# Edge sort of a four-layer graph network: where ranks are worked out, and where the clear of the edge records is waited for

**Profiler page.** The page is one execution under the profiler, slowest core; times in us unless marked ns, Lnnn a source line. Parts: engine busy times, 40 slices in busy tenths (PEclk is TensorE's granted clock), DMA queues, the critical chain, the costliest instruction groups (busy, mean ns, idle before and its releaser), DMA issues. The chain is left out here.

```text
span 8894.0 us, 144327 instructions
## 1 busy us (share of the span) xinstructions
PE 6657.3 (75%) x32672; PEld 4295.6 (48%) x32672; DVE 5276.8 (59%) x15904; ACT 2526.1 (28%) x5657; POOL 3779.4 (42%) x4332
## 2 busy tenths in 40 slices
PE   3656666628999999999985666665888876888787
PEld 3545555524555555555544555554333333555554
DVE  5942222217888888888887999997010013444443
ACT  0100000003333333333332444443000002444443
POOL 0028888844777777777750000000000003666664
PEclk9965555557999999999996555555999977878787
DMA  4002222263332333223331444445767663444445
GB/s 145 0 13 41 41 41 41 42 36 101 86 86 84 85 86 86 84 85 86 86 64 57 135 135 134 134 134 195 319 272 289 272 185 71 113 108 113 109 113 73
DMA packets 1110310, 974.07 MB, mean 110 GB/s; under 512 B 472217, under 2 KB 995754, under 8 KB 1088609
## 3 DMA queue, kind: packets, MB, share of 16 engines
q1 hardware_dynamic: 891617, 668.16, 25.0%
q0 software_dynamic: 122880, 258.93, 12.1%
q10 hardware_dynamic: 95744, 46.16, 1.8%
HBM read 715.81 MB, written 256.22 MB: 109 GB/s over the span
## 5 line engine op out<-in xcount | busy, mean ns | idle before, releaser
L1828 POOL CAST kgate_idx<-meta 128x4 int32 (+1 forms) x220 | 43.2, 196 | 2904.7 <-POOLq L86 2808.3
L577 POOL DMA_INDIRECT edge_records<-place_rec,place_placei x800 | 1051.5, 1314 | 416.9 <-issue 406.2
L939 POOL DMA_INDIRECT gate_glr<-gat_gl,gate_idx x880 | 1051.4, 1195 | 236.4 <-issue 220.9
L1832 POOL DMA_INDIRECT kgate_ns<-kgat_nodes,kgate_idx x880 | 854.0, 970 | 387.7 <-issue 203.0
L1141 DVE CUSTOM_DVE_ANT_0 gate_junk<-gate_b,gate_mask 128x512 bf16<-128x512 f32 x1320 | 875.5, 689 | 129.2 <-PE gate_b L1031 128.7
L1477 PE MATMUL prop_ps<-prop_ab,prop_g 128*64 128x512 f32 (+1 forms) x3500 | 747.3, 566 | 151.2 <-DMA prop_ab<-adjacency 144.4
L1036 PE MATMUL gate_a<-gate_msg,gate_oh 128*128 128x390 f32 x1760 | 711.5, 506 | 117.6 <-DVE gate_msg L1130 117.6
L1319 DVE SCALAR_TENSOR_TENSOR adj_sum<-adj_sum,carry,adj_ps 128x256 f32<-128x256 f32 x1408 | 734.3, 522 | 0.5
L1333 PE MATMUL adj_ps<-adj_os,adj_wd 128*128 128x128 f32 x2816 | 711.3, 434 | 0.0
L1023 PE MATMUL gate_s<-gate_oht,gate_grb 128*128 128x512 f32 x1320 | 677.5, 595 | 0.0
L1280 ACT ACTIVATE adj_dist<-iota,adj_src 128x128 f32<-128x128 f32 x1408 | 449.8, 390 | 745.1 <-DVE adj_sum L1319 684.6
(11 more groups left out here) (321 smaller groups left out, 12897.4 us busy)
## 6 DMA issues: line engine op xcount, KB each, us to landing
prop_ab<-adjacency SPq DMA_DIRECT2D x169, 1600.0 KB, 7.6
adjacency<-adj_sum SPq DMA_DIRECT2D x1056, 128.0 KB, 2.1
kgate_dlrow<-kgate_dst_by_tile SPq DMA_DIRECT2D x220, 256.0 KB
adjacency<-adj_sum ACTq DMA_DIRECT2D x352, 128.0 KB, 2.0
gate_grb<-gat_gr SPq DMA_DIRECT2D x220, 192.0 KB, 2.5
sagee_rows<-adjacency SPq DMA_DIRECT2D x25, 1600.0 KB, 12.4
edge_records<-empty SPq DMA_DIRECT2D x1, 30192.0 KB, 97.8
kgate_er<-edge_records SPq DMA_DIRECT2D x220, 128.0 KB
```

Source lines behind the costliest of these rows:

```text
L577: nc.gpsimd.indirect_dma_start(out=rec_dram, out_offset=bass.IndirectOffsetOnAxis(ap=placei[:, u, j:j + 1], axis=0), in_=rec[:, u, j, :], ...
L939: nc.gpsimd.indirect_dma_start(out=glr[:, u, j, :], out_offset=None, in_=gl_dram, in_offset=bass.IndirectOffsetOnAxis(ap=idx[:, u, j:j + 1 ...
L1832: nc.gpsimd.indirect_dma_start(out=ns[:, u, j, 0:2 * F], out_offset=None, in_=nd_dram, in_offset=bass.IndirectOffsetOnAxis(ap=idx[:, u, j: ...
```

**Old kernel.**

| measure | before |
|---|---|
| median of 3 runs | 8898.0 us (8889.62 to 8919.04) |
| the profiled execution's own time / its span | 8895.75 us / 8894.0 us |
| PE (TensorE) busy | 6657.3 us (75%) |
| DVE (VectorE) busy | 5276.8 us (59%) |
| ACT (ScalarE) busy | 2526.1 us (28%) |
| POOL (GpSimd) busy | 3779.4 us (42%) |
| clear of the edge records (30192 KB), issue to landing | 97.8 us |

**Reference program.**

```python
edge_index = jnp.stack([src, dst])
h = jnp.maximum(_layernorm(x, axis=-1), 0.0)
x = x + _L0_gnn_ref(h, edge_index, W_l, W_r, att, bias)
...
x = x + _L1_gnn_ref(h, edge_index, edge_weight, W0, b0, W1, b1)
...
x = x + _L2_gnn_ref(h, src, dst, W_self, b_self, W_neigh, b_neigh, W_out, b_out)
...
x = x + _L3_gnn_ref(edge_index, h, edge_attr_64, 3125, W1_w, W1_b, W2_w, W2_b, Watt_w, Watt_b)
```

**Modification.** The ranking moves from the counting block into `place_records`, with one buffer for the key rows and comparisons in place of two. The result stays in a small tile of two slots and is added there, not kept for all edges. The wait for the clear moves from the first block to the counting block, so the block that begins `place_records` still comes behind it; the tile `empty` now lives as long. Block numbers (`dblk`, `sblk`) and the names that they are compared with become bf16, and the source's number in its block gets a tile of its own.

```diff
@@ -156,7 +156,7 @@
 @own_semaphores
 def sort_edges(nc, S, c0, k):
 
-    iota, part, ident, identb, ones = k["iota"], k["part"], k["ident"], k["identb"], k["ones"]
+    iota, iotab, part, ident, ones = k["iota"], k["iotab"], k["part"], k["ident"], k["ones"]
     rec_dram = k["rec_dram"]
     dst_in = k["dst"].rearrange("(p j) -> p j", p=EP)
     src_in = k["src"].rearrange("(p j) -> p j", p=EP)
@@ -165,33 +165,33 @@
     with ExitStack() as stack:
         c = Ctx(nc, stack)
         head = c.sb("head", [EP, EJ, META])
-        dblk = c.sb("dblk", [EP, EJ])
-        sblk = c.sb("sblk", [EP, EJ])
-        rank = c.sb("rank", [EP, EJ])
+        dblk = c.sb("dblk", [EP, EJ], BF16)
+        sblk = c.sb("sblk", [EP, EJ], BF16)
+        sloc = c.sb("src_in_block", [EP, EJ])
         before = c.sb("before", [EP, EP])
         keys_in = c.sb("keys_in", [EP, EJ])
         count = c.sb("count", [NB, NB, EJ], BF16)
         total = c.sb("total", [NB, NB, EJ])
         gbase = c.sb("gbase", [NB, 1])
 
+        empty = c.sb("empty", [P, GT, REC])
+
         s_in = S("sort_in")
         v = S("sort_prep")
+        s_empty, s_fill = S("empty_ready"), S("records_cleared")
         with ExitStack() as prep:
             q = Ctx(nc, prep)
             ints = q.sb("ints", [EP, 3, EJ], I32)
-            empty = q.sb("empty", [P, GT, REC])
-            s_empty, s_fill = S("empty_ready"), S("records_cleared")
             with nc.Block() as block:
                 @block.sync
                 def _(sp):
                     sp.dma_start(ints[:, 0, :], dst_in).then_inc(s_in, 16)
                     sp.dma_start(ints[:, 1, :], src_in).then_inc(s_in, 16)
-                    sp.dma_start(rank[:], w_in).then_inc(s_in, 16)
+                    sp.dma_start(sloc[:], w_in).then_inc(s_in, 16)
                     sp.wait_ge(s_empty, 1)
                     rows = rec_dram.rearrange("(g p t) r -> p g (t r)", p=P, t=GT)
                     one = empty[:].rearrange("p t r -> p (t r)").rearrange("p (o r) -> p o r", o=1)
                     sp.dma_start(rows, one.to_broadcast([P, NGA, GT * REC])).then_inc(s_fill, 16)
-                    sp.wait_ge(s_fill, 16)
 
                 @block.vector
                 def _(dve):
...
@@ -214,40 +214,25 @@
 
         with ExitStack() as st:
             q = Ctx(nc, st)
-            keys = q.sb("keys", [EP, 2, BC])
             od = q.sb("od", [EP, 2, BC, NB], BF16)
             os_ = q.sb("os", [EP, 2, BC, NB], BF16)
-            ranks = q.sb("ranks", [EP, 2, BC])
-            same = q.sb("same", [EP, 2, BC, EP], BF16)
-            krow = q.ps("krow", [EP, 2, BC, P])
             cps = q.ps("cps", [NB, 2, 512])
-            s_keys, s_krow, s_ranked = S("keys_copied"), S("key_rows"), S("ranked")
             s_onehot, s_counted, s_stored = S("onehots_ready"), S("counted"), S("count_stored")
             with nc.Block() as block:
+                @block.sync
+                def _(sp):
+                    sp.wait_ge(s_fill, 16)
+
                 @block.scalar
                 def _(act):
-                    def take_keys(n, u, first):
-                        if not first:
-                            act.wait_ge(s_ranked, n - 1)
-                        nc.scalar.copy(keys[:, u, :], keys_in[:, bass.ds(n * BC, BC)]).then_inc(s_keys, 1)
-
                     def store_counts(n, u, first):
                         act.wait_ge(s_counted, n + 1)
                         nc.scalar.copy(count[:, :, bass.ds(n * BC, BC)],
                                        cps[:, u, 0:BC * NB].rearrange("d (j s) -> d s j", s=NB)).then_inc(s_stored, 1)
-                    one_ahead(act, take_keys, store_counts, NBATCH)
+                    two_slots(act, store_counts, NBATCH)
 
                 @block.tensor
                 def _(pe):
-                    def key_rows(n, u, first):
-                        pe.wait_ge(s_keys, n + 1)
-                        if not first:
-                            pe.wait_ge(s_ranked, n - 1)
-                        for j in range(BC):
-                            mm = nc.tensor.matmul(krow[:, u, j, 0:EP], keys[:, u, j:j + 1].to_broadcast([EP, EP]),
-                                                  ident[0:EP, 0:EP], start=True, stop=True)
-                        mm.then_inc(s_krow, 1)
-
                     def count_keys(n, u, first):
                         pe.wait_ge(s_onehot, n + 1)
                         if not first:
@@ -256,29 +241,19 @@
                             mm = nc.tensor.matmul(cps[:, u, j * NB:(j + 1) * NB], od[:, u, j, :], os_[:, u, j, :],
                                                   start=True, stop=True)
                         mm.then_inc(s_counted, 1)
-                    one_ahead(pe, key_rows, count_keys, NBATCH)
+                    two_slots(pe, count_keys, NBATCH)
 
                 @block.vector
                 def _(dve):
                     def prepare(n, u, first):
                         if not first:
                             dve.wait_ge(s_counted, n - 1)
-                        key_onehots(nc, iota, dblk, sblk, n, od[:, u], os_[:, u]).then_inc(s_onehot, 1)
-
-                    def rank_keys(n, u, first):
-                        dve.wait_ge(s_krow, n + 1)
-                        for j in range(BC):
-                            ins = nc.vector.scalar_tensor_tensor(same[:, u, j, :], krow[:, u, j, 0:EP], keys[:, u, j:j + 1],
-                                                                 before[:], ALU.is_equal, ALU.mult,
-                                                                 accum_out=ranks[:, u, j:j + 1])
-                        ins.then_inc(s_ranked, 1)
-                        dve.wait_ge(s_ranked, n + 1)
-                        nc.vector.tensor_copy(rank[:, bass.ds(n * BC, BC)], ranks[:, u, :])
-                    one_ahead(dve, prepare, rank_keys, NBATCH)
+                        key_onehots(nc, iotab, dblk, sblk, n, od[:, u], os_[:, u]).then_inc(s_onehot, 1)
+                    two_slots(dve, prepare, NBATCH)
 
         tables(nc, k, count, total, gbase)
-        place_records(nc, k, dict(head=head, dblk=dblk, sblk=sblk, rank=rank, count=count, total=total,
-                                  gbase=gbase, src_in_block=keys_in, attr_in=attr_in))
+        place_records(nc, k, dict(head=head, dblk=dblk, sblk=sblk, count=count, total=total, keys_in=keys_in,
+                                  before=before, gbase=gbase, src_in_block=sloc, attr_in=attr_in))
 
 
 def two_slots(eng, step, n):
@@ -306,9 +281,9 @@
     use(n - 1, 1, False)
 
 
-def key_onehots(nc, iota, dblk, sblk, n, od, os_):
-
-    names = iota[0:EP, 0:NB].rearrange("p (o s) -> p o s", o=1).to_broadcast([EP, BC, NB])
+def key_onehots(nc, iotab, dblk, sblk, n, od, os_):
+
+    names = iotab[0:EP, 0:NB].rearrange("p (o s) -> p o s", o=1).to_broadcast([EP, BC, NB])
     for blk, to in ((dblk, od), (sblk, os_)):
         which = blk[:, bass.ds(n * BC, BC)].rearrange("p (j o) -> p j o", o=1).to_broadcast([EP, BC, NB])
         ins = nc.vector.tensor_tensor(to, which, names, ALU.is_equal)
@@ -459,9 +434,10 @@
 @own_semaphores
 def place_records(nc, S, k, t):
 
-    iota, identb, rec_dram, degree = k["iota"], k["identb"], k["rec_dram"], k["degree"]
-    head, dblk, sblk, rank, count, total, gbase, src_in_block, attr_in = (
-        t[n] for n in ("head", "dblk", "sblk", "rank", "count", "total", "gbase", "src_in_block", "attr_in"))
+    iota, iotab, ident, identb, rec_dram, degree = (
+        k[n] for n in ("iota", "iotab", "ident", "identb", "rec_dram", "degree"))
+    head, dblk, sblk, count, total, gbase, keys_in, before, src_in_block, attr_in = (
+        t[n] for n in ("head", "dblk", "sblk", "count", "total", "gbase", "keys_in", "before", "src_in_block", "attr_in"))
     with ExitStack() as st:
         q = Ctx(nc, st, "place_")
         od = q.sb("od", [EP, 2, BC, NB], BF16)
@@ -477,6 +453,11 @@
         wsel = q.sb("wsel", [EP, 2, BC, NB])
         hot = q.sb("hot", [EP, 2, BC, P])
         deg_ps = q.ps("deg", [P, 512])
+        keys = q.sb("keys", [EP, 2, BC])
+        ranks = q.sb("ranks", [EP, 2, BC])
+        same = q.sb("same", [EP, BC, EP], BF16)
+        krow = q.ps("krow", [EP, BC, P])
+        s_keys, s_krow, s_ranked = S("keys_copied"), S("key_rows"), S("ranked")
         s_hot, s_deg, s_local = S("src_onehots"), S("degrees"), S("src_in_block_ready")
         s_base, s_turned, s_odt, s_look, s_place = (
             S(n) for n in ("base_ready", "onehots_turned", "turned_copied", "looked_up", "place_ready"))
@@ -500,7 +481,7 @@
                 def prepare(n, u, first):
 
                     span = bass.ds(n * BC, BC)
-                    key_onehots(nc, iota, dblk, sblk, n, od[:, u], os_[:, u])
+                    key_onehots(nc, iotab, dblk, sblk, n, od[:, u], os_[:, u])
 
                     nc.vector.scalar_tensor_tensor(base[:, u].rearrange("d j s -> d s j"), total[:, :, span],
```

(26 more changed lines are left out.)

**After the run.** The kernel now needs 3.7% less time.

The changed kernel takes 8569.49 us (median of 4 runs, 8558.52 to 8575.71) against 8905.08 us (median of 4, 8889.62 to 8919.04): 335.6 us less, a ratio of 0.9626 with a 95% interval of 0.961 to 0.9642. The profiled execution took 8575.71 us, its span 8573.9 us.

A forecast was written before the change was run, and what follows sets the result against it. Serial stages ahead of the first layer were taken to bound the time saved, GpSimd's scatters to pace placing. From 8898 us, minus 328 for the earlier scan, plus 10 for the first batches, gave 8580 us, range 8555 to 8640.

The forecast's parts named there:

- Scan 328 us earlier, near 104 us: Ahead of the first layer: counting starts near 22 us, ends near 102, and the scan starts near 104, 328 us earlier.
- A counting batch was put at 0.8 us: In counting, two overlapping one-hots, eight small matmuls and one ScalarE copy take 0.8 us a batch, 80 us for 100.
- The forecast had both end together: Ahead of the scan: counting ends near 102 us, together with the clear issued at 4.1 us.
- PE in placing at 12.1 of 12.9 us a batch, narrowly inside: In placing, PE's 8.1 us a batch plus key rows at half clock, 4.0, make 12.1, under the scatters' 12.9.
- VectorE from 3.4 to 5.6 us a batch: In placing, the ranks raise VectorE from 3.4 to about 5.6 us a batch, under the scatters' 12.9.
- First batches 8 to 10 us longer: In placing, only the first batches, which wait for PE, lengthen, by 8 to 10 us together.
- Pace of the scatters unchanged: In placing, GpSimd's scatters keep 12.9 us a batch of eight, as the added PE and VectorE work fits under it.
- key rows and ranks in series with the scatters in every batch: In placing, strongest way to slower: 4.0 plus 2.2 us in every batch add 620 us, ending at 9190; slower 0.03.
- A clear that slows the counting: In counting, the clear beside it slows counting to 1.3 us a batch, giving 8630 us.

**Why the prediction was right.**

Forecast were 8580 us and a range of 8555 to 8640; measured were 8569.49 us. The direction, the main mechanism and the size held. Several figures on the way missed, as told below; the terms of the time were off by 1 to 17 us with either sign, so that a miss of only 10.5 us is in part luck.

The main cause is that the stage ahead of the scan shrank from 431.83 to 109.27 us. Before, it was a sum: the clear until 102.3 us, then 100 batches of 3.3 us on VectorE, which was busy 295 of these 329 us, 222 of them with rank comparisons. Now it is the larger of two things side by side, the clear (issued at 4.1 us, 104.7 us long) and 100 batches of 0.65 us that end at 86 us; the clear lands last, at 108.8 us. With the ranking alone put back the scan started at 350.45 us and the kernel took 8829.29 us, 259.8 us more than changed. With the wait for the clear alone put back the scan started at 168.68 us and the kernel took 8620.14 us, 50.7 us more. The removed ranking is thus the larger part, the overlap the smaller. The two are not simply added: beside the long counting the overlap is worth more, as the kernel with the ranking put back still took 77 us less than the one before (8906.36 us beside it).

Point by point:

- **Scan 328 us earlier, near 104 us.** It came 322.6 us earlier, at 109.27. Two terms were mis-sized. A counting batch was put at 0.8 us with loop and semaphores and took 0.65, so counting ended 16 us before the forecast of 102. And the clear was taken to land after 98 us as before, while it needed 104.7 with the counting beside it, 6.9 us more. The forecast had both end together; in fact the clear alone ended the stage, and VectorE idled 23.3 us. Waiting for the clear only behind the tables took the idle away: the scan started at 87.25 us and the kernel took 8553.94 us.
- **PE in placing at 12.1 of 12.9 us a batch, narrowly inside.** It was busy 9.9 us (384.95 us in 500, times 12.8). The forecast priced everything at the granted clock of 0.50, the lower level of 1.2 GHz; as PE did more, the granted clock rose to 0.58 on average, a mixture of that level and 2.4 GHz. With the key rows made twice it rose to 0.72, and the 800 scatters took 2.0 us longer in all. The step that missed is the price at a fixed clock: the margin was not narrow. The Trainium skill, "TensorE: Matmul & The Clock Gate", section "What's actually happening", says that the throttled state is the default and that activity releases it. The traces agree: in placing, 312 busy us of PE in 500 went with 0.50, 385 with 0.58 and 413 with 0.72.
- **VectorE from 3.4 to 5.6 us a batch.** Measured 5.6 (219.06 us in 500, times 12.8).
- **First batches 8 to 10 us longer.** From the start of placing to the first scatter it took 14.5 us where it took 12.0 (270.50 to 284.96, 594.49 to 606.44), 2.5 us more: the first key rows ran on PE while VectorE made its one-hots. This term was mis-sized, and made the forecast 7.5 us too slow at its 10 us.
- **Pace of the scatters unchanged.** It fell from 12.95 to 12.79 us a batch, and first to last scatter from 1293.7 to 1277.2 us. These 16.5 us were not foreseen, and are the largest error of the sum. They come with the ranks being in placing: with them put back into the counting, the scatters took 1294.0 us.

The sum up to the last scatter is 322.6 for the scan and 1.4 for tables and barriers (162.7 before, 161.2 after), less 2.5 for the first batches, and 16.5 for the scatters: 338.0 us, by the traces 1900.15 less 1562.13. The forecast had 318 and started from 8898 us, where the kernel before took 8905.08 beside the changed one. The medians differ by 335.6. The spans of the two profiled executions differ by only 320.1, since the rest of the program took 18.0 us more in the one after; the same code ranged over 35 us in six executions, so that is no effect of the change that these runs can show.

What was feared most, key rows and ranks in series with the scatters in every batch, did not come about: they stand ahead of a wait of 4.5 us a batch for landed scatters, and a second set of key rows left the 800 scatters only 2.0 us longer. A clear that slows the counting did not either: a batch took 0.65 us beside it and 0.65 us behind it.

The cast of the one-hots' inputs to bf16 had no part in the gain: one took 363 ns and had taken 367, and with the ranking put back and bf16 kept, a batch of counting took 3.3 us as before. The Trainium skill, "VectorE: DVE Perf Modes", section "What auto-detection actually checks", asks for every tensor to be 16-bit and of step 1 or -1 for the packed mode of two 16-bit values; here the block numbers are broadcast along the innermost dimension, a step of 0, and the trace agrees with the rule.

**What to carry to other kernels.**

Work that several engines do in a stage that they bound can be moved into a stage bound by something else: here 222 us of VectorE comparisons and the key rows vanished into the idle time of a stage whose pace GpSimd's scatters set. The wait that tells how much fits is the one in the receiving stage that stands behind the place of insertion, in total, times and longest first before and then after, between 380 and 1480 us of each trace:

```profile
DVE place_placei L527 <- DMA edge_records<-place_rec,place_placei: 401.7, 67, 6.1
...
DVE place_placei L515 <- DMA edge_records<-place_rec,place_placei: 389.1, 86, 5.7
```

That is 6.0 us a batch before and 4.5 after. It can be tested by doubling the moved work. A bulk transfer that nobody reads yet should be waited for in the last stage that needs no data of it: waited for in a stage that ends sooner than the transfer, it leaves idle time again, here 23.3 us, of which the wait behind the tables gave back 22.0.

**What the runs showed of the hardware.**

**Scatter issues on GpSimd were longer where they met one long VectorE instruction.** The issue of one scatter takes 1.18 us, and 2.0 to 2.6 us in nearly all cases where it meets `hot`, an f32 comparison of 125x1024 with both inputs in SBUF. The kernel before, in its timeline (start us, us):

```profile
999.07 2.56 POOL L577 DMA_INDIRECT edge_records<-place_rec,place_placei  x1 [0.30 <-issue]
999.34 1.23 DVE L512 TENSOR_TENSOR place_hot<-keys_in,iota 125x1024 f32<-125x1024 f32 x1
...
1010.82 1.18 POOL L577 DMA_INDIRECT edge_records<-place_rec,place_placei  x1 [0.30 <-issue]
...
1011.06 0.37 DVE L314 TENSOR_TENSOR place_od<-dblk,iota 125x200 bf16<-125x200 f32 x1
1011.34 0.36 DVE L314 TENSOR_TENSOR place_os<-sblk,iota 125x200 bf16<-125x200 f32 x1
...
1012.06 1.24 DVE L512 TENSOR_TENSOR place_hot<-keys_in,iota 125x1024 f32<-125x1024 f32 x1
...
1012.30 2.04 POOL L577 DMA_INDIRECT edge_records<-place_rec,place_placei  x1 [0.30 <-issue]
```

Over the 800 scatters of the kernel before, those that meet no `hot` take 1.18 us on average (700 of them), and the 100 others take 107.9 us more than that, for 108.5 us of overlap (both summed from the timeline). The one-hots, with two SBUF inputs too but 0.37 us long, lengthen none. After the change `hot` stands about 0.2 us earlier against the issues, and every second one begins in the last 0.1 us of an issue, which is not lengthened:

```profile
1016.89 1.18 POOL L576 DMA_INDIRECT edge_records<-place_rec,place_placei  x1 [0.30 <-issue]
...
1017.01 0.36 DVE L289 TENSOR_TENSOR place_od<-dblk,iotab 125x200 bf16<-125x200 bf16 x1
...
1018.00 1.23 DVE L493 TENSOR_TENSOR place_hot<-src_in_block,iota 125x1024 f32<-125x1024 f32 x1
1018.37 1.91 POOL L576 DMA_INDIRECT edge_records<-place_rec,place_placei  x1 [0.30 <-issue]
```

The scatter at 1016.89 stays at 1.18 us, and the one behind it takes 1.91 us where its like took 2.04. The other half take about 2.36 us in place of 2.55. That makes 92.3 us of lengthening in place of 107.9, and accounts for 15.6 of the 16.5 us by which placing shrank. This is read from the overlap in the traces; no kernel without `hot` was run, so that `hot` is the cause is not shown. The Trainium skill, "SBUF — State Buffer", section "Who interferes with whom", says that a VectorE instruction with two SBUF inputs contends with a GpSimd instruction that reads SBUF. The rows of `hot` agree, and those of the one-hots do not, with two inputs in SBUF and no longer issue; there the measurement decides.

**The clear landed 6.9 us later with the counting beside it**: 104.7, 104.8 and 104.8 us in the three kernels with the short counting block beside it, 102.7 with the long one, against 97.8 and 97.9 us where counting came behind it. Between 20 and 80 us it moved 350 GB/s in the changed kernel and 352 in the one before, which makes under 0.5 us, so that most of the 6.9 us arises at its end; no other queue moved anything in that time in either trace. The same section of the Trainium skill says that DMA never contends with a compute engine. The later landing does not fit that, but no run shows where it comes from.

**The granted clock of PE rose with the work added to placing.** It was 0.50 at 312 busy us in 500 (62%), 0.58 with one set of key rows more (385 us, 77%), and 0.72 with two (413 us, 83%), so that the second set cost PE only 28 busy us. A stage with a smaller busy share than these 77% had a higher clock: in the counting of the kernel before, PE was busy 226.21 of 320 us (71%) at 1.00 (us; PE, PEld, DVE, ACT, POOL busy; clock; DMA share; GB/s):

```profile
110.00:430.00 320.00, 226.21 (x2370) 204.16 (x2368) 290.37 (x1870) 50.56 (x198) 0.00 (x0) 1.00 0.00 0
```
